# A selective-scan kernel: TensorE's tiles through a ring of three PSUM banks instead of four

## The chip, the cores and the metric

The kernel runs on one core of one Trainium2 chip. The metric is the device time of one execution in microseconds (us). Of the kernel before, three runs were timed, with a median of 2882.77 us.

## What is computed

A small tower of layers over 2048 tokens with 192 channels: two Mamba blocks with 16 states per channel, a third one with 64 states, and then a gated attention and MLP layer. The change touches only the selective scan of the three blocks. Cut to that, the reference does this in each block (u, delta: 2048 x 384; B, C: 2048 x N; A: 384 x N):

```
A_bar = exp(A * delta[..., None])
h[t]  = A_bar[t] * h[t-1] + delta[t, :, None] * B[t, None, :] * u[t, :, None]
y[t]  = sum over n of C[t, n] * h[t, :, n]
y     = (y + D * u) * silu(z)
```

## The kernel before, in words

**Tiling.** The 384 inner channels are 3 groups of 128 (j = 0, 1, 2), each of 4 subgroups of 32 (i = 0..3). The time axis is four chunks of 512 steps (c). The states are taken four at a time (q: 4 steps in blocks 0 and 1, 16 in block 2). One tile holds 32 channels x 4 states on the 128 partitions and 512 steps on the free axis. A *quad* x is the four tiles i = 0..3 of one (c, q, j); quads run with j innermost, then q, then c, and are counted through all three blocks: 48 + 48 + 192 = 288 quads, 1152 tiles. Three quads with the same q share one row of C and one set of diagonals of B (a *group*).

**A quad's work, by engine.**
- TensorE, grow (L1133 to L1147): for tile i, 16 matmuls in the program (32 rows in the trace) multiply delta*u, turned, by diagonals of B and write delta*u*B into one PSUM bank. The bank is B_BANK + i, so the ring has four banks, 4 to 7. Before it, TensorE waits until the scan of the same i in the quad before has read the bank. At a group's first quad it also waits for ScalarE's diagonals.
- ScalarE, decay (L612 to L620): exp(A * delta) into one of four slots, after the scan that read this slot; delta comes from rep (L401), reloaded from DRAM by SP for every chunk, as soon as the last decay of the old chunk for this j is through. In two quads of three ScalarE also makes two of the next group's diagonals after each decay (diag_part, L602), the first of them after the last tile of the running quad (the wait for s_b[NN - 1]). Its carry (L626) keeps the last column of h, and copy_c (L610) moves the row of C to SBUF.
- VectorE, scan (L846 to L852): h = a * h + b along the 512 steps, with b read from PSUM, into one of three slots of h. At the first three quads of a chunk it also takes y of the chunk before (take_y, L843) and multiplies it by the gate.
- POOL (L468): multiplies the quad's four tiles of h by the row of C.
- TensorE, add_up (L1149 to L1161): sums the four states by matmuls with fold into bank j (0 to 2), over all q; for a chunk's last q it first adds D*u (L1156).

**The order of TensorE** is written out by hand and is the same in both kernels: at quad x it issues add_up(x - 2), then, if x % 3 is 0, the row of C for the next group (row_c, L1131, bank 3), then the four tiles of quad x + 1. TensorE's instructions go out in order, so a tile that waits for a scan holds up what follows:

```
for x in range(first, end):
    if x - LAG >= first:
        add_up(x - LAG)
    if x % NJ == 0 and x + NJ < end:
        row_c(x // NJ + 1)
    if x + 1 < end:
        for i in range(NN):
            grow(x + 1, i)
```

Of the kernel before, what the change touches and what calls it, by code (L numbers as in the profile page):

```python
# [20 lines left out]
P = 128  # L21
# [13 lines left out]
NN = 4  # L35
ND = P // NN
# [4 lines left out]
NB = 3  # L41
A_LOG_MAX = 85.0
H_SLOTS = 3
C_BANK, B_BANK = 3, 4
OUT_BANKS = ((3, 4), (5, 6), (0, 1), (2, 7))
GATE_BANKS = (0, 0, 3, 0)
LAG = 2
# [25 lines left out]
def build(nc, x, emb, norm_w, w_in, conv_w, conv_b, x_proj, dt_w, dt_b, a_log, d_skip, w_out, ffn, consts, out):  # L73


    with ExitStack() as ctx:
        def sb(name, shape, dt=F32):
            return ctx.enter_context(nc.sbuf_tensor(name, shape, dt))

        def sem(name):  # L80
            return ctx.enter_context(nc.semaphore(name))


        bank = ctx.enter_context(nc.psum_tensor("bank", [P, 8, CK], F32))
# [18 lines left out]
        state = sb("state", [P, ATT_N // NN, NT])  # L103
# [32 lines left out]
        dtu = xr[:, :, TAPS - 1:]  # L136
# [6 lines left out]
        h_slot = scratch[:, 3 * L // 2:].rearrange("p (s i t) -> p s i t", s=H_SLOTS, i=NN)  # L143
        a_ring = stack_all[:, 2:4, :].rearrange("p a t -> p (a t)").bitcast(F32).rearrange("p (i t) -> p i t", i=NN)
        rep = [delta[:, j, :].rearrange("p (i t) -> p i t", i=NN) for j in range(NJ)]

        def b_diag(gq, nn):

            if gq % 2 == 0 or nn < 2:
                at = (gq % 2) * NN * CK + nn * CK  # L150
                return scratch[:, at:at + CK]
            return c_row[:, nn, :]
# [109 lines left out]
        s_scan = [sem(f"s_scan{i}") for i in range(NN)]  # L262
# [60 lines left out]
        def ck(c):  # L323
            return slice(c * CK, (c + 1) * CK)

        def bn(b, rows=P):
            return bank[0:rows, b, :]
# [13 lines left out]
        def place(k, x):  # L341
            gq, j = divmod(x - QUAD0[k], NJ)
            return gq // BLOCK_Q[k], gq % BLOCK_Q[k], j
# [372 lines left out]
        def _(dve):  # L716
# [58 lines left out]
            for k in range(NB):  # L775
# [50 lines left out]
                for c in (2, 3):  # L826

                    dve.wait_ge(s_exp, NC * k + c + 1)
                    ins = dve.tensor_tensor(delta[:, :, ck(c)], delta[:, :, ck(c)], soft[:, :, ck(c)], ALU.add)
# [4 lines left out]
                for item in range(NJ * NC):  # L834
                    c, j = item // NJ, item % NJ
# [9 lines left out]
                def scan(x, i):  # L845

                    _, q, j = place(k, x)
                    g = NN * j + i
                    dve.wait_ge(s_a[i], x + 1)
                    dve.wait_ge(s_b[i], x + 1)  # L850
                    dve.tensor_tensor_scan(h_slot[:, x % H_SLOTS, i, :], a_ring[:, i, :], bn(B_BANK + i), state[:, q, g:g + 1],  # L851
                                           ALU.mult, ALU.add).then_inc(s_scan[i], 1)  # L852

                first, end = QUAD0[k], QUAD0[k + 1]
                for x in range(first, end):
                    if x - H_SLOTS >= first and place(k, x - H_SLOTS)[1] == BLOCK_Q[k] - 1:
                        take_y(x - H_SLOTS)
                    if x >= H_SLOTS:
                        dve.wait_ge(s_ysum, x - H_SLOTS + 1)
                    for i in range(NN):  # L860
                        scan(x, i)
# [25 lines left out]
            for i in range(2):  # L887
                ins = dve.tensor_scalar(yw[0:CH, i, :], yw[0:CH, i, :], ffn_vec[:, 0, i:i + 1], ffn_vec[:, 1, i:i + 1],
                                        ALU.mult, ALU.add)
# [97 lines left out]
        def _(pe):  # L987
# [9 lines left out]
            for c in range(NC):  # L997
                for i in range(2):
                    for t in range(CK // P):
                        b = c * (CK // P) + t  # L1000
                        if i == 0 and t == 0:
                            pe.wait_ge(s_rows[c], 16 * (CK // P))
                        ins = pe.transpose(bank[0:CH, 2 * c + i, t * P:(t + 1) * P], tok_rows[:, b, i * CH:(i + 1) * CH], ident[:])
# [39 lines left out]
            for k in range(NB):  # L1043
# [3 lines left out]
                at = 0 if k < 2 else n  # L1047
# [29 lines left out]
                for c in range(NC):  # L1077
# [5 lines left out]
                    for j in range(NJ):  # L1083
                        ins = pe.matmul(bn(4 + c % 2, M), w_x_sb[k][:, j, at:at + M], u[:, j, ck(c)], start=j == 0, stop=j == NJ - 1)  # L1084
# [3 lines left out]
                    for b in range(TB * c, TB * c + TB):  # L1088
                        for j in range(NJ):
                            ins = pe.matmul(bank[:, 3, b % 8 * n:b % 8 * n + n], u[:, j, b * P:(b + 1) * P], w_x_sb[k][:, j, 0:n],  # L1090
                                            start=j == 0, stop=j == NJ - 1)
# [21 lines left out]
                for item in range(NJ * NC):  # L1113
                    c, j = item // NJ, item % NJ
# [4 lines left out]
                    for b in range(TB):  # L1119
                        ins = pe.transpose(bank[:, 6 + item % 2, b * P:(b + 1) * P], dtu[:, j, c * CK + b * P:c * CK + (b + 1) * P], ident[:])  # L1120
# [12 lines left out]
                def grow(x, i):  # L1133

                    c, q, j = place(k, x)
                    if i == 0 and j == 0:
                        pe.wait_ge(s_b_diag, NN * TB * (x // NJ + 1))
                    if x:

                        pe.wait_ge(s_scan[i], x)  # L1140
                    for b in range(TB):
                        at = c * CK + b * P + ND * i
                        for nn in range(NN):
                            ins = pe.matmul(bank[ND * nn:ND * nn + ND, B_BANK + i, b * P:(b + 1) * P], dtu[:, j, at:at + ND],  # L1144
                                            b_diag(x // NJ, nn)[:, b * P:(b + 1) * P], start=True, stop=True,
                                            tile_position=(0, ND * nn), skip_group_check=True)
                    ins.then_inc(s_b[i], 1)  # L1147
# [15 lines left out]
                for i in range(NN):  # L1163
                    grow(first, i)
# [8 lines that stand above are left out]
# [36 lines left out]
            for b in range(KT):  # L1209
                ins = pe.transpose(bank[:, 4 + b // 4, (b % 4) * P:(b % 4 + 1) * P],  # L1210
                                   prob_wide[:, b].rearrange("p e m -> p (e m)"), ident[:])
# [25 lines left out]
            for c in range(NC):  # L1237
                for i in range(2):
                    ins = pe.matmul(bn(2 * c + i, CH + i), width_mask_b[:, i * CH:(i + 1) * CH + i], chosen[:, ck(c)],
                                    start=True, stop=True)  # L1240
# [3 lines left out]
            for t, tile in enumerate(TILES):  # L1244
                for c in range(NC):
# [3 lines left out]
                    for i in range(2):  # L1249
                        ins = pe.matmul(bn(item % 8, CH), w1t[0:CH + i, i, HID + tile * CH:HID + (tile + 1) * CH],  # L1250
                                        yw[0:CH + i, i, ck(c)], start=i == 0, stop=i == 1)
# [135 lines left out]
            for c in range(NC):  # L1387
                for i in range(2):
# [3 lines left out]
                    for f in range(9):  # L1392
                        src = mlp[:, f, ck(c)] if f < 6 else xa[:, f - 6, ck(c)]
                        ins = pe.matmul(bn(item % 4, CH), w2t[:, f, i * CH:(i + 1) * CH], src, start=f == 0, stop=f == 8)  # L1394
# [62 lines left out]
```

## Time and profile before

| | |
|---|---|
| median of three runs (lowest to highest) | 2882.77 us (2874.65 to 2888.8) |
| the profiled execution, its own time | 2886.98 us |
| its span, first to last instruction | 2885.2 us |
| mean granted clock of TensorE, as a share of 2.4 GHz | 0.933 |
| first scan to last scan, block 0 | 167 to 414 us |
| first scan to last scan, block 1 | 570 to 813 us |
| first scan to last scan, block 2 | 970 to 1893 us |

In the profile PE is TensorE's matmuls, PEld its weight loads, DVE is VectorE, ACT ScalarE, POOL GpSimd. A row of a timeline has the start, the time taken, the engine, the line of the kernel, what it writes and reads, and how many like it were merged. The square brackets hold the idle time of the engine just before and what ended it; "issue" stands for nothing that the profile shows. Idle times under some tenths of a microsecond are partly not shown. Columns of a window are the busy time of each engine, with the number of instructions in parentheses.

### The profile page before, as it was taken

What the parts mean: (1) busy time and instruction counts of PE and PEld (TensorE: products, weight loads), DVE (VectorE), ACT (ScalarE), POOL (GpSimd) and SP (SyncE); (2) the same over time, 40 slices, a digit from 0 to 9 for tenths busy, and PEclk for the clock granted to TensorE, in tenths of its full rate; (3) what the DMA queues carried; (4) which work ended last, traced back from release to release, by engine and by line L of the source; (5) the groups of instructions that cost most, each with busy time, mean ns of one, the idle gap of its engine ahead of it and who ended that gap; (6) DMA issues with size and microseconds to landing.
All of it is one profiled execution on the core that took longest, in us unless ns stands there. A gap on an engine that the chain in (4) does not pass through costs nothing.

```text
span 2885.2 us, 100124 instructions
## 1 busy us (share of the span) xinstructions
PE 2635.9 (91%) x44274; PEld 1558.1 (54%) x44274; DVE 2293.1 (79%) x2559; ACT 1915.1 (66%) x3858; POOL 1455.8 (50%) x361
## 2 busy tenths in 40 slices
PE   5989999899999899999999999985589989999998
PEld 2467763477744677787777777734232222222233
DVE  4689976699956899999999999956278878888421
ACT  2678854688826799899899989922316556566720
POOL 2268870398931599899999989941300000000000
PEclk8799997899998999999999999995759999999999
DMA  3033300322200200200200110010230010000000
GB/s 58 28 76 71 67 3 1 92 57 47 47 1 22 79 4 4 47 4 4 48 4 4 26 25 4 4 42 1 80 117 6 11 28 6 11 6 1 1 1 22
DMA packets 50642, 83.69 MB, mean 29 GB/s; under 512 B 14076, under 2 KB 21247, under 8 KB 50240
## 3 DMA queue, kind: packets, MB, share of 16 engines
q1 hardware_dynamic: 47776, 69.78, 9.9%
q0 software_dynamic: 2464, 7.87, 1.3%
q8 instruction: 336, 5.51, 0.8%
q14 instruction: 66, 0.54, 0.1%
HBM read 55.46 MB, written 20.45 MB: 26 GB/s over the span
## 4 chain that ended last, share of the span: by engine, by line
PE 55%; issue 19%; DVE 19%; DMA 3%; ACT 2%; SPq 1%; POOL 1%; DVEq 0%; ACTq 0%; POOLq 0%
PE bank L1144 16%; DVE scratch L851 12%; PE bank L1275 6%; PE bank L1304 5%; PE bank L1288 5%; PE bank L1158 4%; PE bank L1053 2%; PE bank L1177 2%; PE bank L1394 2%; PE bank L1345 1%; PE bank L1084 1%; PE bank L1156 1%; DVE region L811 1%; DMA stack<-c_row 1%; PE bank L1102 1%
## 5 line engine op out<-in xcount | busy, mean ns | idle before, releaser
L468 POOL TENSOR_TENSOR scratch<-scratch,c_row 128x2048 f32<-128x2048 f32 x288 | 1316.9, 4594 | 137.7 <-ACT state L626 136.6
L851 DVE TENSOR_TENSOR_SCAN scratch<-stack,state,bank 128x512 f32<-128x512 f32 x1152 | 1355.8, 1257 | 38.0 <-PE bank L1144 29.3
L1144 PE MATMUL bank<-scratch,region 128*32 128x128 f32 x27648 | 1096.3, 274 | 38.1 <-issue 32.9
L1144 PEld LDWEIGHTS bank<-scratch,region 128*32 128x32 f32 x27648 | 999.7, 110 | 210.2 <-issue 149.0
L620 ACT ACTIVATE stack<-region,a 128x512 f32<-128x512 f32 x1152 | 819.8, 715 | 97.1 <-DVE scratch L851 79.8
L932 DVE TENSOR_REDUCE max_part<-bank 128x1 f32<-128x512 f32 x768 | 478.3, 683 | 127.7 <-PE bank L1275 127.3
L1144 PE MATMUL bank<-c_row,region 128*32 128x128 f32 x9216 | 547.7, 274 | 1.7 <-issue 1.7
L698 ACT ACTIVATE scratch<-bank 128x1024 f32<-128x1024 f32 x384 | 373.0, 1021 | 230.9 <-PE bank L1304 230.7
L1144 PEld LDWEIGHTS bank<-c_row,region 128*32 128x32 f32 x9216 | 496.0, 110 | 5.0 <-issue 4.9
L602 ACT ACTIVATE scratch<-ident,weights 128x128 f32<-128x128 f32 x1152 | 390.1, 389 | 34.8 <-DVE region L812 17.9
L1158 PE MATMUL bank<-scratch,fold 128*32 128x512 f32 x2304 | 303.6, 596 | 2.5 <-issue 2.5
L1275 PE MATMUL bank<-region,stack 96*128 96x512 bf16 x512 | 193.1, 426 | 37.7 <-DMA stack<-qk_parts 33.0
L335 POOL DMA_DIRECT2D stack<-qk_parts x8 | 5.5, 682 | 417.7 <-ACT scratch L698 417.7
L1288 PE MATMUL bank<-scratch,region 128*32 128x512 f32 x1536 | 205.0, 609 | 0.5 <-ACT scratch L698 0.4
L1304 PE MATMUL bank<-stack,region 99*128 (+1 forms) x512 | 158.6, 397 | 14.0 <-DMA stack<-c_row 12.6
L460 POOL TENSOR_TENSOR region<-region,scratch 128x1536 f32<-128x1536 f32 x6 | 20.5, 3430 | 253.9 <-ACT scratch L547 253.9
L1275 PEld LDWEIGHTS bank<-region,stack 96*128 (+1 forms) x512 | 43.6, 102 | 188.9 <-DVE max_part L932 113.5
L1053 PE MATMUL bank<-region,weights 96*128 96x512 f32 x288 | 142.8, 658 | 0.0
L602 ACT ACTIVATE c_row<-ident,weights 128x128 f32<-128x128 f32 x384 | 130.8, 389 | 0.0
L1053 PEld LDWEIGHTS bank<-region,weights 96*128 96x128 f32 x288 | 60.0, 211 | 85.5 <-issue 83.3
L1304 PEld LDWEIGHTS bank<-stack,region 99*128 99x128 bf16 x512 | 49.0, 101 | 92.6 <-ACT scratch L698 21.5
L626 ACT ACTIVATE state<-scratch 128x4 f32<-128x4 f32 x288 | 57.6, 200 | 61.5 <-DVE scratch L851 61.5
(200 smaller groups left out, 2102.1 us busy)
## 6 DMA issues: line engine op xcount, KB each, us to landing
region<-delta_rows SPq DMA_DIRECT2D x144, 256.0 KB, 6.3
delta_rows<-region SPq DMA_DIRECT2D x12, 768.0 KB, 3.4
qk_parts<-scratch SPq DMA_DIRECT2D x12, 384.0 KB
qk_parts<-region SPq DMA_DIRECT2D x12, 384.0 KB
stack<-qk_parts POOLq DMA_DIRECT2D x8, 384.0 KB, 3.8
stack<-scratch SPq DMA_DIRECT2D x12, 128.0 KB, 2.4
region<-qk_parts SPq DMA_DIRECT2D x1, 1536.0 KB, 8.9
stack<-qk_parts SPq DMA_DIRECT2D x4, 384.0 KB, 11.7
```

Source lines behind the costliest of these rows:

```text
L468: pool.tensor_tensor(h_slot[:, x % H_SLOTS], h_slot[:, x % H_SLOTS], cr, ALU.mult).then_inc(s_hc, 1)
L602: act.activation(b_diag(gq, nn)[:, b * P:(b + 1) * P], ident[:], ACT.Copy, scale=b_turned[:, TB * c + b, NN * q + nn:NN * q + nn + 1]).the ...
L620: act.activation(a_ring[:, i, :], rep[j][:, i, :], ACT.Exp, scale=a_sb[k][:, NN * j + i, q:q + 1]).then_inc(s_a[i], 1)
L698: act.activation(p_slot[:, 2 * (kt % 2) + half], bank[:, 2 * half:2 * half + 2, :], ACT.Exp).then_inc(f_p, 1)
L851: dve.tensor_tensor_scan(h_slot[:, x % H_SLOTS, i, :], a_ring[:, i, :], bn(B_BANK + i), state[:, q, g:g + 1], ALU.mult, ALU.add).then_inc( ...
L932: dve.tensor_reduce(max_part[:, m // 4, m % 4:m % 4 + 1], bank[:, 5 + m % MAX_RING, :], AX_X, ALU.max).then_inc(f_mred, 1)
L1053: ins = pe.matmul(bn(b), w_in_sb[:, i, m * P:(m + 1) * P], xn[:, i, ck(c)], start=i == 0, stop=i == 1)
L1144: ins = pe.matmul(bank[ND * nn:ND * nn + ND, B_BANK + i, b * P:(b + 1) * P], dtu[:, j, at:at + ND], b_diag(x // NJ, nn)[:, b * P:(b + 1) * ...
L1158: ins = pe.matmul(bank[ND * i:ND * i + ND, j, :], fold[:], h_slot[:, x % H_SLOTS, i, :], start=q == 0, stop=q == BLOCK_Q[k] - 1, tile_posi ...
L1275: pe.matmul(bank[:, 5 + m % MAX_RING, :], q_stack[0:KR, q_cols(c, head, P, qt * P)], k_stack[g % 2][0:KR, head, r * CK:(r + 1) * CK], star ...
L1288: ins = pe.matmul(bank[32 * h:32 * h + 32, 4, :], v_sb[:, kt, HG * g + h, :], p_slot[:, 2 * (kt % 2) + h // 2, h % 2, :], start=kt == 0, s ...
L1304: ins = pe.matmul(bank[:, h, :], k_stack[g % 2][0:KR + 3, h, kt * P:(kt + 1) * P], q_stack[0:KR + 3, q_cols(c, h, CK)], start=True, stop=True)
```

## The change

The tiles of B*delta*u are numbered through, 4 * x + i. Tile number m is now written to bank B_BANK + m % 3, so banks 4, 5 and 6 are used in turn and bank 7 not at all in the scan. Before tile m TensorE waits for the scan of tile m - 3. Nothing else differs: the instructions and their order on every engine, the ring of decays and the slots of h are as before.

```diff
-C_BANK, B_BANK = 3, 4
+C_BANK, B_BANK, B_RING = 3, 4, 3
...
-                    dve.tensor_tensor_scan(h_slot[:, x % H_SLOTS, i, :], a_ring[:, i, :], bn(B_BANK + i), state[:, q, g:g + 1],
+                    dve.tensor_tensor_scan(h_slot[:, x % H_SLOTS, i, :], a_ring[:, i, :], bn(B_BANK + (NN * x + i) % B_RING), state[:, q, g:g + 1],
                                            ALU.mult, ALU.add).then_inc(s_scan[i], 1)
...
-                    if x:
-
-                        pe.wait_ge(s_scan[i], x)
+                    before = NN * x + i - B_RING
+                    if before >= 0:
+
+                        pe.wait_ge(s_scan[before % NN], before // NN + 1)
                     for b in range(TB):
                         at = c * CK + b * P + ND * i
                         for nn in range(NN):
-                            ins = pe.matmul(bank[ND * nn:ND * nn + ND, B_BANK + i, b * P:(b + 1) * P], dtu[:, j, at:at + ND],
+                            ins = pe.matmul(bank[ND * nn:ND * nn + ND, B_BANK + (NN * x + i) % B_RING, b * P:(b + 1) * P], dtu[:, j, at:at + ND],
```

What moves is a wait, by one tile. TensorE's instructions at the start of block 0, before (each tile is 16 matmuls, s_scan0 to s_scan3 count the scans of i = 0 to 3):

```order
L1144 MATMUL bank<-scratch,region 32x128 x63
L1131 MATMUL bank<-stack,weights 128x512 [waits s_c_row]
L1144 MATMUL bank<-scratch,region 32x128 [waits s_scan0]
L1144 MATMUL bank<-scratch,region 32x128 x15
L1144 MATMUL bank<-scratch,region 32x128 [waits s_scan1]
```

And now:

```order
L1145 MATMUL bank<-scratch,region 32x128 x47
L1145 MATMUL bank<-scratch,region 32x128 [waits s_scan0]
L1145 MATMUL bank<-scratch,region 32x128 x15
L1131 MATMUL bank<-stack,weights 128x512 [waits s_c_row]
L1145 MATMUL bank<-scratch,region 32x128 [waits s_scan1]
```

The fourth tile of a quad now waits for the first scan of its own quad, and the first tile of the next quad for the second scan, not the first.

## Rows read from the trace of the kernel before

**Rows 1.** The page: busy time, share of the span, instructions of each engine.
```profile
PE 2635.9 (91%) x44274; PEld 1558.1 (54%) x44274; DVE 2293.1 (79%) x2559; ACT 1915.1 (66%) x3858; POOL 1455.8 (50%) x361
```

**Rows 2.** The page, groups: count, busy, mean ns, idle before and its releaser.
```profile
L851 DVE TENSOR_TENSOR_SCAN scratch<-stack,state,bank 128x512 f32<-128x512 f32 x1152 | 1355.8, 1257 | 38.0 <-PE bank L1144 29.3
...
L620 ACT ACTIVATE stack<-region,a 128x512 f32<-128x512 f32 x1152 | 819.8, 715 | 97.1 <-DVE scratch L851 79.8
```

**Rows 3.** Busy time by stretch: mid-chunk, reload of rep, after a pause.
```profile
core 0: us, PE busy (x) PEld busy (x) DVE busy (x) ACT busy (x) POOL busy (x), PEclk, DMA share, GB/s
1000.00:1190.00 190.00, 188.81 (x5554) 150.20 (x5550) 190.00 (x163) 178.42 (x437) 185.79 (x42) 1.00 0.03 7
1187.00:1203.00 16.00, 13.51 (x394) 10.96 (x388) 15.35 (x14) 13.97 (x35) 15.59 (x4) 1.00 0.92 195
1206.30:1209.60 3.30, 3.30 (x29) 1.13 (x31) 1.01 (x2) 1.41 (x4) 2.60 (x1) 0.50 0.00 0
```

**Rows 4.** Timeline mid-chunk: start, length, engine, line, count, idle before.
```profile
999.43 12.97 DVE L851 TENSOR_TENSOR_SCAN scratch<-stack,state,bank 128x512 f32<-128x512 f32 x11
...
1002.86 1.04 PE L1158 MATMUL bank<-scratch,fold 128*32 128x512 f32 x8
...
1004.16 3.70 PE L1144 MATMUL bank<-scratch,region 128*32 128x128 f32 x128
...
1007.68 1.04 PE L1158 MATMUL bank<-scratch,fold 128*32 128x512 f32 x8
...
1008.54 3.72 PE L1144 MATMUL bank<-scratch,region 128*32 128x128 f32 x124
...
1011.28 0.81 PEld L1144 LDWEIGHTS bank<-scratch,region 128*32 128x32 f32 x32 [0.21 <-DVE scratch L851]
```

**Rows 5.** VectorE's waits over the scan stages: total us, times, longest.
```profile
DVE scratch L851 <- PE bank L1144: 29.3, 44, 3.7
DVE region L843 <- PE bank L1158: 26.5, 14, 7.0
```

**Rows 6.** Timeline of VectorE at the first boundary of the third block.
```profile
1200.01 3.62 DVE L851 TENSOR_TENSOR_SCAN scratch<-stack,state,bank 128x512 f32<-128x512 f32 x3 [0.28 <-PE bank L1144]
1205.34 1.28 DVE L851 TENSOR_TENSOR_SCAN scratch<-stack,state,bank 128x512 f32<-128x512 f32 x1 [1.71 <-PE bank L1144]
1208.16 0.69 DVE L843 TENSOR_TENSOR region<-bank,region 128x512 f32<-128x512 f32 x1 [1.55 <-PE bank L1158]
1210.34 4.79 DVE L851 TENSOR_TENSOR_SCAN scratch<-stack,state,bank 128x512 f32<-128x512 f32 x4 [1.48 <-PE bank L1144]
...
1215.87 9.48 DVE L851 TENSOR_TENSOR_SCAN scratch<-stack,state,bank 128x512 f32<-128x512 f32 x8 [0.15 <-PE bank L1144]
```

**Rows 7.** Timeline of TensorE over the same boundary.
```profile
1197.91 1.06 PE L1158 MATMUL bank<-scratch,fold 128*32 128x512 f32 x8 [1.74 <-issue]
...
1204.77 0.43 PE L1144 MATMUL bank<-scratch,region 128*32 128x128 f32 x8 [2.52 <-issue]
...
1208.58 4.20 PE L1144 MATMUL bank<-scratch,region 128*32 128x128 f32 x128
...
1213.77 1.07 PE L1158 MATMUL bank<-scratch,fold 128*32 128x512 f32 x8
1214.65 3.68 PE L1144 MATMUL bank<-scratch,region 128*32 128x128 f32 x128
```

**Rows 8.** The page: the queue of instructions, packets, MB, share.
```profile
q8 instruction: 336, 5.51, 0.8%
```

**Rows 9.** The line of C's row: count, ns min/median/max, first and last start.
```profile
L1131 PE MATMUL bank<-stack,weights x96: 389/390/607, 165.2 to 1867.1; 96*128 96x512 bf16 x96
```

**Rows 10.** Timeline of the first block's start.
```profile
165.51 3.26 PE L1144 MATMUL bank<-scratch,region 128*32 128x128 f32 x111
...
167.00 2.45 DVE L851 TENSOR_TENSOR_SCAN scratch<-stack,state,bank 128x512 f32<-128x512 f32 x2 [1.86 <-ACT stack L620]
```

**Rows 11.** Timeline of POOL, mid-chunk.
```profile
1119.71 13.75 POOL L468 TENSOR_TENSOR scratch<-scratch,c_row 128x2048 f32<-128x2048 f32 x3 [0.31 <-ACT state L626]
```

## The prediction

> **What bounds the kernel now.** I read the shares of the page first, then the stages by windows, then two stretches instruction by instruction. TensorE is busy for 91% of the span, VectorE for 79% [rows 1]. The share says little, since only the scan stages are touched: 1152 scans of 1.257 us [rows 2], four to each of 288 quads. In the middle of the long scan stage VectorE is busy for 190.00 of 190 us, while TensorE has 188.8, ScalarE 178.4 and POOL 185.8, and the clock is full [rows 3]. So inside a chunk VectorE's scans set the pace: eleven of them take 12.97 us [rows 4], and with 1.257 us for one [rows 2] that is (12.97 - 1.257) / 10 = 1.171 us from start to start, **4.69 us for a quad**. The other engines are close behind, which is why the slack needs care.
>
> The second regime is where a chunk of 512 steps ends and the next begins (9 such places: four chunks in each of three blocks), and the start of each block (3). There VectorE waits for TensorE: 29.3 us over 44 scans and 26.5 us over 14 readings of y [rows 5]. At the boundary near 1200 us it waits 0.28, 1.71, 1.55 and 1.48 us, and 0.15 us even at the third quad [rows 6]. TensorE itself stands still for 1.74 and 2.52 us with nothing charged but "issue", then has three long blocks with no gap [rows 7]. I read these two pauses as instructions not yet there: they fall into the 16 us in which the reloads of rep fill the DMA engines to 0.92, where mid-chunk the share is 0.03 [rows 3], and the instruction queue has 5.51 MB to bring in 336 packets [rows 8]. After them the granted clock is 0.50 (1.2 GHz) over 3.3 us [rows 3].
>
> The Trainium skill's page "Runtime: NRT & Kernel Launch" (Instruction fetch mechanics) says that each engine fetches its instructions by its own DMA queue while it runs and that a block's cost is mostly hidden. In mid-chunk the trace agrees, as VectorE never waits there; at the boundaries the 1.74 and 2.52 us above speak against it.
>
> **The change, part by part.** No instruction is added or taken away; what differs is the bank and the scan that a tile waits for. Tile i of a quad, before, needed the same scan of the quad before (four tiles back). Now it needs the scan three tiles back, one scan (1.17 us) later.
>
> *Where the slack is now.* TensorE's block of four tiles at 1008.54 waits before its last tile until 1011.28 [rows 4], 0.05 us after a scan ended (999.43 + 12.97 - 1.17 = 1011.23). That is the last scan of the quad before. The first scan of the block's own quad therefore began at about 1011.15, though its tile was ready at 1008.54 + 1.08 = 1009.62. (1.22 us pass from a tile's first matmul to its scan when VectorE waits, 1214.65 to 1215.87 [rows 6, 7]; some 1.08 are the tile, the rest the signal.) So the lead is about 1.4 us there, and about 1.1 us in the quad before, whose fold and row of C come ahead of the tiles (1004.16).
>
> *Inside a chunk.* Tile 3 must now wait for scan 0 of its own quad. It starts at 1011.15 + 1.26 + 0.05 = 1012.46. Then come the rest: 0.88 us to the fold (a block of four takes 1007.68 - 1004.16 = 3.52), 0.86 us from fold to next tile (1008.54 - 1007.68), or 1.30 us with the row of C between (1004.16 - 1002.86), and 1.22 us to the scan. Without C: 1015.42, due at 1011.15 + 4.69 = 1015.84, so 0.4 us to spare and nothing lost. With C: 1015.86, **0.02 us late**. The tile that begins right after a wait takes up to 0.02 us more, so I bound this step by 0 and 0.06 us and take 0.04, for C comes 96 times [rows 9] and 84 of them are away from boundaries and starts: 84 x 0.04 = **3.4 us** (0 to 5). The loss doesn't build up, as the two quads after it have the 0.4 us.
>
> *At the nine boundaries.* TensorE comes there with a lead of about 1.1 us now, and of nothing after. In each, VectorE ends up waiting for TensorE, and the third quad of the new chunk still starts by TensorE, after blocks without a gap [rows 6, 7]. A lead that is missing at the entrance is thus missing at the exit: at most one scan, 1.17 us each. It is less where TensorE's pause ends with the transfers at a fixed moment, whatever TensorE did before; the reloads are released by ScalarE's decays, which follow VectorE and not TensorE. Ends: 9 x 1.17 = 10.5, and 0. I take 1.1 each, **10 us**, since the pauses begin where TensorE runs out of instructions, and it runs out as much later as it starts later.
>
> *At the three starts.* The first tiles of a block went out with no wait at all, from 165.51; now the fourth waits for scan 0, which began at 167.00 [rows 10]. It goes out at 167.00 + 1.26 + 0.05 = 168.3, against 165.51 + 3 x 0.88 = 168.15. The following tiles are held by one scan at most. Bounds 0 and 1.17 each; I take 0.6, nearer the middle because VectorE waited there for ScalarE too: **2 us**.
>
> *Edits costed at nothing, and their cover.* (a) ScalarE builds the diagonals of the next group after tile 3 of the running quad is done. That tile now ends 1.17 us later, some 1.2 us after scan 0 of its quad, where ScalarE has only a decay of 0.715 us [rows 2] to do first, so once in three quads ScalarE stands for about 0.5 us. VectorE needs that decay's successor a quad later; the cover is over 2 us. (b) Its carry comes up to 0.5 us later, and POOL with it. POOL does three products in 13.75 us and then pauses 0.31 us [rows 11], so it absorbs part. A product started at 1011.5 ends 4.6 us later, at 1016.1; its fold is due after tile 3 of the next quad but one, near 1018.0: 1.9 us of cover, 1.4 with the delay. If that went, TensorE would wait at the fold and VectorE soon after. (c) The fold frees a slot of h; it now ends about 3.3 us into a quad and is needed at 4.69. (d) In a stretch at half clock TensorE is the slower one and never waits for a scan, so the ring costs nothing there.
>
> **Sum**: 3.4 + 10 + 2 = 15.4 us. Against the profiled execution, 2886.98 us (span 2885.2), that is 2902.4. That execution was 4.2 us above the median, so against the median of 2882.77 the forecast is **2898 us**, 0.53% more.
>
> **The rivals.**
> 1. *Absorbed at the boundaries.* The pause ends when the reloads of rep end, not a fixed time after TensorE asks. For it: the transfers take their 16 us anyway. Against: VectorE still waits for TensorE long after they are over [rows 6]. Then only 3.4 + 2 remain: 2888 us. This is the case that isn't slower; half a per cent is 14.4 us, so more than 1 us of the ten must go (that is in the forecast's own range), and here all of it does. Chance 0.17.
> 2. *The ring of four was never needed.* If the signals are quicker than 1.22 us and the pauses are fixed, about 0 to 2 us: 2884 us. For it: slack of 0.4 us in two quads of three. Chance 0.08.
> 3. *The clock falls more often.* TensorE, held in shorter steps, might be granted 0.50 once more at each boundary. A stretch of 3.3 us at half speed [rows 3] costs 1.65 us: 9 x 1.65 = 15 more, 2913 us. Against: the work in a quad and the sum of TensorE's pauses stay the same, and mid-chunk the granted clock is 1.00 [rows 3]. Chance 0.09. The Trainium skill's page "TensorE: Matmul & The Clock Gate" (A second HAM failure mode: psum-queue depth-cycling) says that cycling through PSUM banks with many short idles makes the clock go up and down; mid-chunk, where such idles (0.21 us before the last tile) are already there [rows 4], the trace doesn't agree.
> 4. *ScalarE and POOL become the bound.* If the late diagonals push ScalarE past its share (178.4 of 190 us busy), a lag of 0.3 us in each of 96 groups gives 29 us more, 2927. Against: covers (a) and (b). Chance 0.05.
> 5. *Faster.* TensorE comes later to its missing instructions, waits less, and keeps its clock: if all nine boundaries had a half-clock stretch, 15 us would be saved, and rival 1's 10 us not lost: 2882.8 - 15 + 5.4 = 2873 us. Little speaks for it, as only some boundaries show such a stretch. Chance 0.03.
>
> **How the numbers follow.** The forecast has 0.58. Its own range is 2891 to 2904, from the bounds of its terms; about two thirds of it lie over 2897.2, which is 0.5% above the median and about what a measurement of this kernel can tell. Slower: 0.38 + 0.09 + 0.05 = 0.52. Within half a per cent: 0.20 + 0.17 + 0.08 = 0.45. Faster: 0.03. The range of 2885 to 2910 takes in rival 1 and the near part of rival 3, and leaves out rivals 2, 4 and 5.
>
> **What would show it.** Mid-chunk, eleven scans should again take 12.97 to 13.1 us, with VectorE waiting for TensorE by some 0.05 us once in three quads. TensorE's last tile of a quad should start 0.05 us after the first scan of that quad, with waits for VectorE also before the third tile. VectorE's waits for TensorE over the scan stages (29.3 + 26.5) should grow by 10 to 15 us, about 1.1 at each boundary. ScalarE should wait for a tile before its diagonals once in three quads, some 0.5 us each, where it hardly waits now. I am wrong if a chunk's interior takes longer than 4.75 us a quad (rival 4, or a signal slower than I read), if the boundaries cost the same as before (rival 1), or if the granted clock of the scan stages is lower (rival 3).

## The result: 2908 us, 0.9% more, and the profile after

| | before | change |
|---|---|---|
| median of four runs (lowest to highest) | 2882.84 us (2874.65 to 2888.8) | 2908.22 us (2902.86 to 2913.69) |
| ratio, 95% interval | | 1.0090 (1.0059 to 1.0121) |
| span of the profiled execution | 2885.2 us | 2911.9 us |
| granted clock of TensorE | 0.933 | 0.931 |

The change is slower, by 25.4 us by the medians. The forecast was 15.4 us more, 2898 us; the measured time lies within the range of 2885 to 2910, 2 us from its upper end, and above the 2891 to 2904 that the forecast gave as its own. The interval of the ratio spans 17 to 35 us.

The page of the kernel after, total busy times and two groups (the columns are those of [rows 1] and [rows 2]):

```profile
PE 2652.5 (91%) x44274; PEld 1548.3 (53%) x44274; DVE 2301.9 (79%) x2559; ACT 1916.3 (66%) x3858; POOL 1456.4 (50%) x361
...
L851 DVE TENSOR_TENSOR_SCAN scratch<-stack,state,bank 128x512 f32<-128x512 f32 x1152 | 1363.3, 1258 | 51.0 <-PE bank L1145 41.5
...
L602 ACT ACTIVATE scratch<-ident,weights 128x128 f32<-128x128 f32 x1152 | 390.2, 389 | 66.7 <-PE bank L1145 48.3
```

No instruction came or went. VectorE's scans wait 41.5 us for TensorE where they waited 29.3 [rows 2], and ScalarE now waits 48.3 us for a tile before it makes diagonals, where it waited 16.7. VectorE's waits over the whole execution (total, times, longest), before:

```profile
DVE region L843 <- PE bank L1158: 34.8, 16, 7.0
DVE scratch L851 <- PE bank L1144: 29.3, 44, 3.7
```

and after:

```profile
DVE scratch L851 <- PE bank L1145: 41.5, 48, 5.3
DVE region L843 <- PE bank L1159: 35.8, 16, 7.0
```

That is 12.2 and 1.0 us more, 13 together, as the prediction had it (10 to 15). Most of L843's waits lie elsewhere: behind the last scan of each block VectorE waits 7.0 and 1.4 us for y in both kernels, 25 us in all. [Rows 5] stop at 1900 us and so hold only two of these three pairs; of their 26.5 us some 10 belong to the boundaries. Waits under 0.15 us aren't in this view.

**Mid-chunk** they show as a longer row for the same number of scans. A run of 129 scans in the long block, VectorE's timeline, first of the kernel before:

```profile
1249.87 151.22 DVE L851 TENSOR_TENSOR_SCAN scratch<-stack,state,bank 128x512 f32<-128x512 f32 x129
```

and of the change:

```profile
1248.88 152.20 DVE L851 TENSOR_TENSOR_SCAN scratch<-stack,state,bank 128x512 f32<-128x512 f32 x129
```

0.98 us over 129 scans is 0.03 us a quad, or 0.09 us in each group of three. The place is the one that was forecast. All engines, mid-chunk, after; the first row is VectorE, the third the weight load of a quad's last tile:

```profile
1103.61 7.20 DVE L851 TENSOR_TENSOR_SCAN scratch<-stack,state,bank 128x512 f32<-128x512 f32 x6
...
1106.08 0.81 PEld L1145 LDWEIGHTS bank<-scratch,region 128*32 128x32 f32 x32 [0.36 <-DVE scratch L851]
1106.98 1.04 PE L1159 MATMUL bank<-scratch,fold 128*32 128x512 f32 x8
1107.96 0.39 PE L1131 MATMUL bank<-stack,weights 96*128 96x512 bf16 x1
1108.28 1.52 PE L1145 MATMUL bank<-scratch,region 128*32 128x128 f32 x48
```

The last tile waits for VectorE (0.36 us), the fold follows 0.90 us later, the row of C, and the next quad's first tile at 1108.28, 2.20 us after the wait ended. With the 1.22 us to the scan read in [rows 6, 7] this is 3.42 us, as against 3.38 us that are free (1011.15 + 4.69 - 1012.46 in the terms of the prediction). The lead can be read off the trace too. From the last matmul of a quad's first tile to that tile's scan it took 1.28 us before where the row of C comes first (1.6 and 1.7 us in the other two quads of a group); now it takes 0.16 us there (0.5 and 0.6), which is what passes when VectorE does wait. The other engines' waits between 1020 and 1190 us of the change:

```profile
PEld bank L1145 <- DVE scratch L851: 12.2, 36, 0.4
...
ACT state L626 <- DVE scratch L851: 5.3, 12, 0.4
ACT scratch L602 <- PE bank L1145: 5.0, 12, 0.4
POOL scratch L468 <- ACT state L626: 3.7, 12, 0.3
```

In 36 quads TensorE waits for a scan 36 times by more than 0.15 us, each time at the last tile; before the third tile it waits about 0.1 us once in three quads. ScalarE waits for a tile 12 times by 0.4 us, once in three quads, and POOL's pause is still 0.3 us: the cover was there.

**At the boundary** that [rows 6] show, VectorE's timeline after:

```profile
1203.81 9.54 DVE L851 TENSOR_TENSOR_SCAN scratch<-stack,state,bank 128x512 f32<-128x512 f32 x8
1213.56 4.79 DVE L851 TENSOR_TENSOR_SCAN scratch<-stack,state,bank 128x512 f32<-128x512 f32 x4 [0.21 <-PE bank L1145]
1221.25 0.69 DVE L843 TENSOR_TENSOR region<-bank,region 128x512 f32<-128x512 f32 x1 [2.89 <-PE bank L1159]
1223.05 4.79 DVE L851 TENSOR_TENSOR_SCAN scratch<-stack,state,bank 128x512 f32<-128x512 f32 x4 [1.11 <-PE bank L1145]
...
1229.16 4.79 DVE L851 TENSOR_TENSOR_SCAN scratch<-stack,state,bank 128x512 f32<-128x512 f32 x4 [0.73 <-PE bank L1145]
...
1234.71 5.97 DVE L851 TENSOR_TENSOR_SCAN scratch<-stack,state,bank 128x512 f32<-128x512 f32 x5 [0.16 <-PE bank L1145]
```

The waits are 0.21, 2.89, 1.11, 0.73 and 0.16 us, 5.1 in all; in [rows 6] they were 5.2, and 0.37 us more at 1199.04, before the first taking of y. So this boundary alone doesn't show the loss. TensorE's pauses differ from kernel to kernel, and a difference of 1.17 us is lost among them. That is what the experiments had to get round.

### The profile page after: what moved, and what is told of

Its sections match the earlier page's. It is cut to its first block, busy times and chain, and to the rows that moved or that the text cites. A ratio compares the mean times of both kernels' runs of the same rounds, so it can differ in the third digit from the quotient of the medians.

```text
span 2911.9 us, 100124 instructions
## 1 busy us (share of the span) xinstructions
PE 2652.5 (91%) x44274; PEld 1548.3 (53%) x44274; DVE 2301.9 (79%) x2559; ACT 1916.3 (66%) x3858; POOL 1456.4 (50%) x361
## 4 chain that ended last, share of the span: by engine, by line
PE 41%; issue 28%; DVE 24%; DMA 3%; ACT 2%; SPq 1%; POOL 1%; DVEq 0%; ACTq 0%; POOLq 0%
DVE scratch L851 16%; PE bank L1276 6%; PE bank L1145 5%; PE bank L1305 5%; PE bank L1289 5%; PE bank L1178 2%; PE bank L1395 2%; PE bank L1159 2%; DVE region L792 2%; PE bank L1346 1%; DVE region L811 1%; PE bank L1157 1%; PE bank L1084 1%; PE bank L1053 1%; DMA stack<-c_row 1%
## 5 line engine op out<-in xcount | busy, mean ns | idle before, releaser
L851 DVE TENSOR_TENSOR_SCAN scratch<-stack,state,bank 128x512 f32<-128x512 f32 x1152 | 1363.3, 1258 | 51.0 <-PE bank L1145 41.5
L1145 PE MATMUL bank<-scratch,region 128*32 128x128 f32 x27648 | 1111.6, 275 | 50.4 <-issue 33.7
L1145 PEld LDWEIGHTS bank<-scratch,region 128*32 128x32 f32 x27648 | 988.9, 110 | 249.6 <-issue 145.2
L1145 PEld LDWEIGHTS bank<-c_row,region 128*32 128x32 f32 x9216 | 488.5, 110 | 4.5 <-issue 4.4
L602 ACT ACTIVATE scratch<-ident,weights 128x128 f32<-128x128 f32 x1152 | 390.2, 389 | 66.7 <-PE bank L1145 48.3
L463 POOL TENSOR_TENSOR region<-region 128x1536 f32<-128x1536 f32 x12 | 48.3, 4023 | 98.0 <-DVE region L812 98.0
```

The source lines that it names most:

```text
L602: act.activation(b_diag(gq, nn)[:, b * P:(b + 1) * P], ident[:], ACT.Copy, scale=b_turned[:, TB * c + b, NN * q + nn:NN * q + nn + 1]).the ...
L1145: ins = pe.matmul(bank[ND * nn:ND * nn + ND, B_BANK + (NN * x + i) % B_RING, b * P:(b + 1) * P], dtu[:, j, at:at + ND], b_diag(x // NJ, nn ...
```

## The experiments

The kernel before ran on the same chip beside each of these, and a ratio is against those runs. It is not the quotient of two medians: for the wait alone the medians differ by 18 us, while the ratio gives 25.

| kernel | median, us | ratio, 95% interval |
|---|---|---|
| wait alone, four banks | 2907.77 | 1.0086 (1.0059 to 1.0113) |
| wait of the last tile alone, four banks | 2900.88 | 1.0054 (1.0031 to 1.0077) |
| three banks, row of C later | 2902.56 | 1.0055 (1.0033 to 1.0077) |
| three banks, fold earlier | 2966.25 | 1.0278 (1.0254 to 1.0303) |
| four banks, no reload | 2855.07 | 0.9875 (0.9855 to 0.9895) |
| three banks, no reload | 2871.53 | 0.9937 (0.9918 to 0.9956) |
| four banks, row of C later | 2881.22 | 0.9977 (0.9959 to 0.9996) |
| two banks (one run) | 3145.96 | 1.089, no interval |
| four banks, D*u pairs spread | 2885.44 | 0.9976 (0.9961 to 0.9990) |
| three banks, D*u pairs spread | 2906.92 | 1.0073 (1.0052 to 1.0093) |
| four banks, pairs spread, C later | 2885.84 | 0.9983 (0.9969 to 0.9997) |
| four banks, pairs spread in the long block | 2880.53 | 0.9979 (0.9966 to 0.9991) |

### The wait without the banks

The banks are those of before, only the wait is that of the change:

```diff
-                    if x:
-
-                        pe.wait_ge(s_scan[i], x)
+                    before = NN * x + i - 3
+                    if before >= 0:
+                        pe.wait_ge(s_scan[before % NN], before // NN + 1)
```

> Four banks as before, but TensorE waits for the scan three tiles back, as in the change. If the wait alone costs (theory one: the lost lead), this is as slow as the change: about 25 us over the kernel before, a quad with the row of C takes 4.745 us mid-chunk and the one after it 4.71. If the banks themselves matter (theory two: which bank is written beside the one that is read), it is within 5 us of the kernel before.

The ratio is 1.0086, that of the change 1.0090, and the interior of an undisturbed chunk is as long as in the change to 0.06 us. The wait is enough to give the cost, and theory two is out. By their intervals the banks themselves could still be worth some 12 us either way at the boundaries; mid-chunk the rows leave them nothing.

### The wait of the last tile alone

```diff
-                    if x:
-
-                        pe.wait_ge(s_scan[i], x)
+                    before = NN * x + i - (3 if i == 3 else 4)
+                    if before >= 0:
+                        pe.wait_ge(s_scan[before % NN], before // NN + 1)
```

> Four banks; only the last tile of a quad waits three tiles back, the other three wait four back as before. Theory one says that mid-chunk this wait alone delays the fold, so the interior is as in the change (4.715 us a quad, +7 us in all), and at boundaries, where tiles go out without waiting, the lead entering is the same as in the change: +15 to +25 us. If the loss came from all four waits, a quarter of it is left, +6 us.

Measured 1.0054, so about 15.6 us (9 to 22 by the interval). The interior is that of the change to 0.04 us, VectorE's timeline:

```profile
1248.75 152.16 DVE L851 TENSOR_TENSOR_SCAN scratch<-stack,state,bank 128x512 f32<-128x512 f32 x129
```

So mid-chunk one of the four waits does it all, the one with the fold behind it. In total it lies at the low end of the 15 to 25 us expected, and its interval leaves out a quarter of the loss (6 us).

### The row of C out of the path

```diff
-                    if x % NJ == 0 and x + NJ < end:
-                        row_c(x // NJ + 1)
                     if x + 1 < end:
                         for i in range(NN):
                             grow(x + 1, i)
+                            if i == 1 and x % NJ == 0 and x + NJ < end:
+                                row_c(x // NJ + 1)
```

> The change, with the row of C issued between the second and third tile instead of ahead of the first. Theory one: the path from the last tile over the fold to the next first tile is 0.43 us shorter in one quad of three, so mid-chunk quads go back to 4.69 us and 7 us of the loss return (about +17 over before); the boundary part stays. If the 4.745 us quads come from something else, such as POOL being late, nothing changes (+25).

With three banks:

```profile
1249.90 151.21 DVE L851 TENSOR_TENSOR_SCAN scratch<-stack,state,bank 128x512 f32<-128x512 f32 x129
```

The interior is back at 151.21, the boundaries are not: 1.0055, 16 us over before (10 to 22 by the interval). The same edit with four banks is the control.

> The kernel before with the row of C issued between the second and third tile. With four banks the lead of 1.1 us covers the row of C wherever it stands, so mid-chunk stays at 4.69 us and the time is within 5 us of before. If the place of the row of C had a use of its own (ScalarE gets it at another time), this shows it, and the gain seen with three banks would have to be corrected by it.

Its 129 scans take 151.21 us as well, and its time was 0.23% under before. That looked like a gain of its own, but on top of the spread pairs below the same edit changed nothing (0.9983 against 0.9976), and no row shows where it would come from. I take it as scatter, so the 10 us that the ratios give for the row of C with three banks (1.0090 less 1.0055) agree with the 7 us of the rows within their intervals.

### The fold one tile earlier: a new wait instead

```diff
-                    if x - LAG >= first:
-                        add_up(x - LAG)
                     if x % NJ == 0 and x + NJ < end:
                         row_c(x // NJ + 1)
                     if x + 1 < end:
-                        for i in range(NN):
+                        for i in range(NN - 1):
                             grow(x + 1, i)
+                    if x - 1 >= first and x + 1 < end:
+                        add_up(x - 1)
+                    if x + 1 < end:
+                        grow(x + 1, NN - 1)
```

> The change, with the fold of a quad issued between the third and the last tile, where TensorE would wait for the scan, and not behind the last tile. The path from the wait to the next quad's first tile is then 0.86 us shorter, so TensorE keeps a lead of about 0.9 us with three banks. Theory one: mid-chunk 4.69 us a quad and most of the boundary loss back, 0 to +8 us over before. Rival: the boundaries lose by the pauses of TensorE that fall otherwise, not by the lead; then it stays at +15 or more. A risk is that POOL's product isn't there at the earlier place; then TensorE waits at the fold and the mid-chunk quad grows.

It was the risk that came true: 80 us or 2.8% over before, 54 more than the change. All engines, mid-chunk:

```profile
1124.00 4.60 POOL L468 TENSOR_TENSOR scratch<-scratch,c_row 128x2048 f32<-128x2048 f32 x1 [0.83 <-ACT state L626]
...
1128.65 1.07 PE L1159 MATMUL bank<-scratch,fold 128*32 128x512 f32 x8 [0.41 <-POOL scratch L468]
...
1130.73 7.36 DVE L851 TENSOR_TENSOR_SCAN scratch<-stack,state,bank 128x512 f32<-128x512 f32 x6 [0.45 <-PE bank L1145]
```

The product ends at 1128.60, the fold starts behind it, the last tile behind the fold, and VectorE waits 0.45 us. I read the rest as a circle through four engines that runs slower than VectorE: the later tile holds up ScalarE's diagonals, so the carry and then POOL's next product come later still (0.83 us of idle time at POOL); no run takes that circle apart. In the change the fold starts 1.06 to 1.34 us after POOL's product ends (products begun between 1020 and 1120 us), near the 1.4 us of cover (b). Here the fold comes ahead of the last tile (0.90 us) and of the wait before it (0.36 us), and that uses the cover up: it starts 0.05 us after each product ends. The edit therefore says nothing on the boundaries.

### The boundary without its pauses

The reloads of rep are left out in both kernels. All chunks of a block then use the delta of its first chunk:

```diff
-                for c in range(NC):
+                for c in range(1):
                     for j in range(NJ):
...
-                        act.wait_ge(s_rep[j], 16 * NN * (NC * k + c + 1))
+                        act.wait_ge(s_rep[j], 16 * NN * (k + 1))
```

Four banks:

> Four banks. The reloads of rep at the nine boundaries are left out (delta of a block's first chunk is used for all four, so the output is not the reference's), and with them the 16 us of full DMA engines. If TensorE's pauses there are instructions that come late behind these transfers, the pauses of 1.5 to 3 us vanish at the boundaries, the three boundary quads take about 5.4, 5.5 and 5.5 us instead of 6 to 10, and the kernel is 25 to 40 us faster than before. If the pauses have another cause, they stay and the time is within 5 us of before.

Three banks:

> The same with three banks; to be read against the one with four. Theory one (the lead that is missing at the entrance is missing at the exit, since the matmuls of D*u make TensorE the slower one there in any case): 9 x 1.1 at the boundaries, 7 mid-chunk, 2 at the starts, so 15 to 20 us slower than four banks without reload. Rival (the boundary loss is pauses that are longer or no longer hidden): only the 7 mid-chunk and 2 to 3 at the starts, about 10 us slower.

VectorE's timeline at the first boundary of the long block, four banks (L843 takes y):

```profile
1178.22 0.67 DVE L843 TENSOR_TENSOR region<-bank,region 128x512 f32<-128x512 f32 x1
1178.80 4.78 DVE L851 TENSOR_TENSOR_SCAN scratch<-stack,state,bank 128x512 f32<-128x512 f32 x4
1183.50 0.67 DVE L843 TENSOR_TENSOR region<-bank,region 128x512 f32<-128x512 f32 x1
1184.08 4.78 DVE L851 TENSOR_TENSOR_SCAN scratch<-stack,state,bank 128x512 f32<-128x512 f32 x4
1188.79 0.67 DVE L843 TENSOR_TENSOR region<-bank,region 128x512 f32<-128x512 f32 x1
1189.39 51.66 DVE L851 TENSOR_TENSOR_SCAN scratch<-stack,state,bank 128x512 f32<-128x512 f32 x44
```

and three banks:

```profile
1191.15 0.67 DVE L843 TENSOR_TENSOR region<-bank,region 128x512 f32<-128x512 f32 x1
1191.95 4.79 DVE L851 TENSOR_TENSOR_SCAN scratch<-stack,state,bank 128x512 f32<-128x512 f32 x4
1196.66 0.67 DVE L843 TENSOR_TENSOR region<-bank,region 128x512 f32<-128x512 f32 x1
1197.95 4.79 DVE L851 TENSOR_TENSOR_SCAN scratch<-stack,state,bank 128x512 f32<-128x512 f32 x4 [0.63 <-PE bank L1145]
1202.67 0.67 DVE L843 TENSOR_TENSOR region<-bank,region 128x512 f32<-128x512 f32 x1
1203.50 36.60 DVE L851 TENSOR_TENSOR_SCAN scratch<-stack,state,bank 128x512 f32<-128x512 f32 x31 [0.17 <-PE bank L1145]
```

Without the reloads the long pauses at the boundaries are gone, and with them 36 us (0.9875 gives 1.25%); the nine boundaries of the two profiled executions differ by 36 us as well. That a reload holds up ScalarE, and VectorE through it, is not the reason: before, ScalarE's waits for the data of rep (over 0.15 us) all lie at the block starts. From the first taking of y to the third quad's scans it takes 11.17 us (1178.22 to 1189.39) with four banks and no wait at all; with three it takes 12.35 us (1191.15 to 1203.50). The scans' starts give the loss exactly: summed over each boundary from the last quad of the old chunk to the third of the new, the nine differences are 1.16 to 1.18 us, **one scan each, at every boundary**. The lead shows why. From the last matmul of a quad's first tile to that tile's scan it takes, with four banks, 1.6 us in the last quad of the old chunk and 1.1, 0.4 and 0.2 us in the first three of the new one: the boundary's work uses the lead up, and only just. With three banks it takes 0.5 us and then 0.2 three times; there is no lead left to use, and VectorE waits. The starts of the three blocks differ by 0.3, -0.1 and 0.5 us, the interiors by 6.8 us in all. That makes 10.5 + 0.7 + 6.8 = 18 us; the two ratios differ by 0.0062, 18 us.

### Two banks

```diff
-C_BANK, B_BANK, B_RING = 3, 4, 3
+C_BANK, B_BANK, B_RING = 3, 4, 2
```

> Two banks. By the path that I read in the change: second scan of a quad ends, 0.05, last tile 0.88, fold to first tile 0.86 (with the row of C 1.30), 1.22 to the scan; the first scan of the next quad then starts 3.0 us (3.45) after that end and two more scans end 2.4 us later: about 5.45 us a quad, 5.9 with the row of C, mean 5.6 instead of 4.69. Over 288 quads that is 230 to 260 us over before. If each wait costs its full scan in every tile, it would be 4.69 + 1.17 or more, over 330.

3145.96 us, 257 us over before. VectorE mid-chunk:

```profile
1202.56 5.00 DVE L851 TENSOR_TENSOR_SCAN scratch<-stack,state,bank 128x512 f32<-128x512 f32 x4 [0.48 <-PE bank L1145]
1208.04 5.00 DVE L851 TENSOR_TENSOR_SCAN scratch<-stack,state,bank 128x512 f32<-128x512 f32 x4 [0.48 <-PE bank L1145]
1213.98 2.45 DVE L851 TENSOR_TENSOR_SCAN scratch<-stack,state,bank 128x512 f32<-128x512 f32 x2 [0.94 <-PE bank L1145]
```

5.48 us from quad to quad and 5.94 with the row of C, where the path gave 5.45 and 5.9. The path over the fold thus fits to 0.04 us. It was a single run, but 257 us lie far outside any scatter seen here.

### A lump of TensorE's work, and a version that beats both

The pair of D*u matmuls, 1.05 us, stood at the last three folds of a chunk. It is moved inside:

```diff
-                    if q == BLOCK_Q[k] - 1:
+                    if q == ((4 * j + 4) if k == 2 else j + 1):
                         pe.matmul(bn(j), diag[:, j, :], u[:, j, ck(c)], start=False, stop=False, skip_group_check=True)
```

> Four banks. The pair of D*u matmuls of each j (1.05 us of TensorE) is issued at a fold inside the chunk, a different one for each j, and not at the last three folds of a chunk (one pair stays at the end in the short blocks). Theory: at a boundary TensorE is the slower one after its pauses, so up to 3 x 1.05 us there come back in the long block and 2 x 1.05 in the short ones, while mid-chunk the lead of 1.1 us hides the pair: 9 to 20 us under before. If TensorE is not what a boundary waits for, nothing changes.

> The same with three banks. With no lead mid-chunk the pair isn't hidden there: a quad with it takes about 5.3 to 5.75 us and the quad after it some tenths more, so two to three times 0.7 to 1.0 us per chunk are paid inside, against up to the same back at the boundary. So it should be within 10 us of the change, and 20 us or more slower than four banks with the same order; that difference is what the fourth bank is worth where TensorE has lumps of work.

> Four banks, D*u pairs spread as before, and the row of C between the second and third tile. If the slightly lower time with the row of C later was more than scatter, this is again some 5 us under the kernel with the pairs spread alone; if it was scatter, the two are the same within 5 us.

With four banks the long block's 129 scans take 151.33 us, so a pair is nearly hidden; at a boundary where TensorE's pauses are short (the first of the long block) VectorE then doesn't wait. With three it is paid inside: a chunk's interior takes 1.7 to 3.8 us more than in the kernel with three banks and no reload. VectorE of the kernel with three banks, mid-chunk:

```profile
1052.87 27.27 DVE L851 TENSOR_TENSOR_SCAN scratch<-stack,state,bank 128x512 f32<-128x512 f32 x23 [0.71 <-PE bank L1145]
```

0.9976 against 1.0073: the fourth bank is worth 28 us in this order (21 by the medians) and about 25 in the old one, which the intervals don't tell apart. With four banks it is 7 us under before, less than the 9 to 20 expected. In the two short blocks, with four quads of a j in a chunk, the interiors took 0.4 to 2.8 us longer each, perhaps because the pairs come before TensorE has its lead again (not tested). So the last kernel spreads them in the long block alone (`if q == ((4 * j + 4) if k == 2 else BLOCK_Q[k] - 1)`):

> Four banks; the D*u pairs are spread inside the chunk in the long block alone, where 16 quads per j leave room, and stay at the chunk's end in the two short blocks, where the spreading cost 1 us or more in each chunk's interior. Theory: the long block's 5 to 7 us stay saved, the short blocks are as before, so 5 to 10 us under before in all. If it is within 2 us of the version spread everywhere (0.24% under before), the short blocks' interiors were paid back at their boundaries.

```profile
1202.17 0.69 DVE L843 TENSOR_TENSOR region<-bank,region 128x512 f32<-128x512 f32 x1
1202.76 4.81 DVE L851 TENSOR_TENSOR_SCAN scratch<-stack,state,bank 128x512 f32<-128x512 f32 x4
...
1213.32 11.84 DVE L851 TENSOR_TENSOR_SCAN scratch<-stack,state,bank 128x512 f32<-128x512 f32 x10
```

At its first long boundary VectorE doesn't wait (rows above, its timeline), though rep is reloaded. Short pauses have a part in that: TensorE stood still for 1.3 us there, against 1.7 and 2.5 us before. It measures 0.9979 (0.9966 to 0.9991), 6 us under before and 32 under the change, within the 5 to 10 expected. It is no faster than the version spread everywhere, though, which is the sign named for a loss paid back; but the intervals cover each other, so whether the short blocks pay theirs back isn't settled.

## Why the prediction was right, and where a term was off

- **The mechanism** was right: a tile that waits three scans back, not four, takes one scan off TensorE's lead. The wait alone gives the loss within the noise, and the lead of a quad behind a row of C fell from 1.28 to 0.16 us, nearly one scan.
- **At the boundaries** 10 us were forecast, at 1.1 each out of 0 to 1.17. Without reloads it is 1.17 at each of nine, 10.5 us. The argument "missing at the entrance, missing at the exit" held to 0.01 us. With reloads no single boundary shows it, as the pauses differ by more; in sum the nine are longer than before by 8.7 us in the change, 5.1 with the wait alone, 14.7 with that of the last tile and 7.2 with the row of C later, one execution each. The prediction counted all 26.5 us of L843 in [rows 5] as waits at boundaries; 16.6 of them lie behind the last scans of blocks 0 and 1. No term of the sum rests on that.
- **Mid-chunk** 3.4 us were forecast and about 7 measured: this is the term that was mis-sized, and it lies outside its own bounds of 0 to 5. The path to the scan was 0.02 us short in each of two places (0.90 us, not 0.88, from the waiting tile to the fold, and 1.24, not 1.22, to the scan), and I took 0.04 out of 0 to 0.06. A scan that had to wait also holds VectorE up by 0.03 us more: 1.28 us where one that follows directly takes 1.25. The starts of the scans show both: of three quads one takes 4.745 us and the next 4.71, where before all took 4.69, together 0.08 to 0.09 a group.
- **At the starts** 2 us were forecast, and without reloads it is 0.7: VectorE waits there for ScalarE and for TensorE's first pauses anyway.
- **The sum** of these three is 18 us, and the medians differ by 25.4. Of the 7 us left I can't say where they are. That 2908 falls inside the range at all, with 2 us to spare, is partly luck: the terms' upper bounds (5, 10.5 and 3.5) add up to 19 us, 2902, and the forecast's own range of 2891 to 2904 doesn't follow from them. In the profiled execution of the change the starts of the blocks (3.3 us), the interiors in block 1 and the stages that the change doesn't touch (3.8 us) are all longer, and in the kernel with the wait alone each is other again. 18 us lies within both kernels' intervals, so it may be scatter, or longer pauses met with less lead; the pair without reloads can't tell, as it has no pauses at the boundaries.
- **Rival 1** (absorbed at the boundaries while rep is reloaded) is refuted by the row of C moved: with the interior back at 151.21 us and the reloads in place, the kernel is still 16 us over before, where rival 1 leaves 2. **Rivals 2 and 5** (2884 and 2873 us) are refuted by the time itself. **Rival 3** is refuted: mid-chunk the clock is 1.00, over the kernel 0.931 against 0.933, and in the scan stages it is 0.50 for 23.9 us before and 27.3 us after, one stretch of 3.4 us more and not nine. **Rival 4** is refuted: ScalarE waits 0.4 us once in three quads, as cover (a) had it at 0.5, and POOL's pause stays 0.3. The circle it feared did come up when the fold was moved.

## What to carry to other kernels

The depth of a ring is worth what its lead covers. Take the path from the wait (here scan, tile, fold, row of C, tile, scan) and lay it beside the consumer's time: if it is longer, the difference is paid in every turn; if it is shorter, the lead is paid once wherever the producer is the slower one: here one scan for the one bank that was given up. Before a bank is given up, or a lump of work is moved, count these places. And where pauses scatter by more than the effect, take away what causes them in both kernels, rather than read one boundary.

## What the runs showed of the hardware

- At the boundaries TensorE's pauses of 1 to 4 us that the profile charges to "issue" go away with the reloads (those at the block starts, 1.6 to 4.5 us, stay). Without the reloads VectorE waits for nothing at the first boundary of the long block, and TensorE is busy throughout, with a DMA share of 0.01 instead of 0.92 [rows 3]. The windows of the kernel with four banks and no reload (columns as there):

```profile
1178.00:1194.00 16.00, 16.00 (x426) 11.82 (x421) 16.00 (x16) 13.20 (x33) 14.51 (x4) 1.00 0.01 3
```

  In tiles they sit at the same instructions in kernel after kernel (tile 3 of quad 60, tile 2 of quad 192), only their length changes: 1.5, 4.1, 2.8 and 2.9 us at quad 60 (before, the change, the wait alone, the last tile's wait alone). The trace's DMA records tie them to the instruction queue. Mid-chunk in the kernel before, its 16 KB packets start 4.5 us apart, at most 5.1. At the boundaries there are twelve pauses of over 0.9 us, and each ends 1.3 to 1.7 us after such a packet has landed that started 6.6 to 8.9 us behind the one before it. The packets themselves take little longer (0.9 to 1.4 us, against about 1.0 mid-chunk): what is late is their start. Without the reloads, with four banks, they are at most 6.3 us apart behind the block starts, and no boundary has such a pause. How a reload makes their start late no run shows.
- Together with what follows them they cost 36 us, more than the ring's fourth bank. Five of the seven stretches at half clock (3.4 us each) in the scan stages before lie at boundaries; without the reloads none does.
- A VectorE scan after a wait takes 1.28 us, one right behind another 1.25 us; 0.03 us a wait was about half of the mid-chunk loss that I had missed.
